# Two attention layers on one core: two denominator columns beside the high half, two masks a head made by ScalarE, E turned one step later, first masks spread over the support stage

### What does this kernel compute?

```python
# layer 0
support = (x @ weight).reshape(N, H, D).transpose(1, 0, 2)
logits = f1 + f2                                  # (H, N, 1) and (H, 1, N)
w = where(logits >= 0, logits, 0.2 * logits)
attn = softmax(where(w * adj != 0, w, -1e30)) * mask
out = (attn @ support) + bias + x @ proj_w + proj_b
x1 = layernorm(x + out)
# layer 1
h = x1 @ edge_w
e = where(adj > 0, h @ h.T, -9e15)
out = adj * (softmax(x1 @ node_w, axis=0) * softmax(e, axis=1)) @ (x1 @ w1) + b1
y = layernorm(x1 + out)
```

### What was edited?

1. `XW` goes from 129 to 130: both denominator columns (the high and the low float16 part) stand beside the high half of the support. Its products have 130 columns, those of the low half 128; the high half's two column sums are added in `denominator`, and the scaling by the key's ratio moves into `add_head` (`unratio`).
2. Of each head's 64 masks, ScalarE makes two (the negative branch of tile 1 of quads 1 and 4) with a Relu; TensorE waits for them by `mask_act`.
3. Layer 1: a chunk of E is turned, unloaded and stored one step later, and ScalarE unloads before it saves.
4. The first signs, edges and masks are made at tiles 13 to 22 of the support instead of 21 to 27, and wait for their own quad of the adjacency alone.

```diff
-XW = DH + 1
+XW = DH + 2
-SIGNS_AT, EDGES_AT, MASKS_AT = (21, 22, 23, 24), (24, 25, 26, 27), (24, 25)
+SIGNS_AT, EDGES_AT, MASKS_AT = (13, 15, 17, 19), (16, 18, 20, 22), (17, 19)
...
+    ACT_QUADS, ACT_TILE = (1, 4), 1
...
-        nc.vector.tensor_scalar(dinv[:], part[:, 0, :, DH], 1e-30, ratio, ALU.max, ALU.mult
-                                ).then_inc(s["den_done"], 1)
+        nc.vector.scalar_tensor_tensor(out=dinv[:], in0=part[:, 0, :, DH], scalar=1e-30, in1=part[:, 0, :, DH + 1],
+                                       op0=ALU.max, op1=ALU.add).then_inc(s["den_done"], 1)
...
-        nc.vector.tensor_tensor(out=ys, in0=part[:, 0, :, 0:DH], in1=ys, op=ALU.add).then_inc(s["y_added"], 1)
+        nc.vector.scalar_tensor_tensor(out=ys, in0=part[:, 0, :, 0:DH], scalar=unratio, in1=ys,
+                                       op0=ALU.mult, op1=ALU.add).then_inc(s["y_added"], 1)
...
                     pe.wait_ge(s["mask_done"], hh * NT + q * 4 + t4 + 1 + MASK0)
+                    if q in ACT_QUADS and t4 == ACT_TILE:
+                        pe.wait_ge(s["mask_act"], hh * len(ACT_QUADS) + ACT_QUADS.index(q) + 1)
...
-                            op = nc.tensor.matmul(slot(h % 2, i), mask[q % 2][:, t4, br, it * P:(it + 1) * P],
-                                                  xs[:, h, bass.ds(q * 4 + t4, 1), br, pt, 0:XW].rearrange(
+                            w = (XW, DH)[pt]
+                            op = nc.tensor.matmul(slot(h % 2, i)[:, 0:w], mask[q % 2][:, t4, br, it * P:(it + 1) * P],
+                                                  xs[:, h, bass.ds(q * 4 + t4, 1), br, pt, 0:w].rearrange(
...
+            def lower_mask(c, h, q):
+
+                tile = q * 4 + ACT_TILE
+                act.wait_ge(s["edge_done"], (c * H + h) * NP + tile // 2 + 1 + EDGE0)
+                act.wait_ge(s["mask_free"], (c * H + h) * NT + tile - 7 + FREE0)
+                nc.scalar.activation(mask[q % 2][:, ACT_TILE, 1, :], sign[q % 2][:, ACT_TILE // 2, ACT_TILE % 2, :],
+                                     ACT.Relu, scale=k.qm[:, 1, h, bass.ds(tile, 1)]).then_inc(s["mask_act"], 1)
...
                         if (c, h, q) > (0, 0, 1):
                             signs(c, h, q)
+                        if q - 1 in ACT_QUADS:
+                            lower_mask(c, h, q - 1)
...
-                for br, op in ((0, ALU.max), (1, ALU.min)):
+                by_act = q in ACT_QUADS and t4 == ACT_TILE
+                for br, op in ((0, ALU.max),) if by_act else ((0, ALU.max), (1, ALU.min)):
...
+    def turned_at(t, i):
+
+        return [step for step in ((t, i - 2), (t - 1, NC - 1)) if step in TURN and (step[0] == t or i == 0)]
+
...
-                    if (t, i - 1) in TURN:
-                        turn(t, i - 1)
+                    for step in turned_at(t, i):
+                        turn(*step)
...
+                    for step in turned_at(t, i):
+                        unload(*step)
                     if (t, i) in TURN:
                         save(t, i)
-                    if (t, i - 1) in TURN:
-                        unload(t, i - 1)
```

More of the change, by code:

```diff
@@ L191, in front @@
     small, bank, ident, f12 = k.small, k.bank, k.ident, k.f12
-    peak, gmax, key_scale, ratio = small[:, 0:5], small[:, 5:10], small[:, 10:11], small[:, 11:12]
+    peak, gmax, key_scale, unratio = small[:, 0:5], small[:, 5:10], small[:, 10:11], small[:, 11:12]
     l1_peak, l1_max = small[:, 12:14], small[:, 14:16]
@@ L215, in front @@
     k.cast = [[sem(f"cast{u}_{i}") for i in range(NK)] for u in range(2)]
-    aT_in = sem("p0_aT_in")
+    k.aT_in = [sem(f"aT_in{i}") for i in range(NQ)]
     scaled, x_high, x_low, mm, y_done, s_hi, s_lo, f_ps, f_done = (sem("p0_" + n) for n in (
@@ L261, in denominators @@
     def denominators(dve, t):
-        slots = k.xs[:].rearrange("p h t a b n -> p h (t a b) n")
-        return nc.vector.tensor_copy(slots[:, :, t * 4:(t + 8) * 4, DH],
-                                     den[:, :, t:t + 8, :].rearrange("p h t c -> p h (t c)"))
+        slots = k.xs[:].rearrange("p h t a b n -> p h (t a) (b n)")
+        return nc.vector.tensor_copy(slots[:, :, t * 2:(t + 8) * 2, DH:DH + 2],
+                                     den[:, :, t:t + 8, :].rearrange("p h t (a b) -> p h (t a) b", a=2))
     k.open_high, k.open_low, k.open_den = high, low, denominators
@@ L292, in turn_quad @@
                 sp.dma_start_transpose(k.aT[:, 4 * q:4 * q + 4, :], bf_dram[0:IC, q * IC:(q + 1) * IC]
-                                       ).then_inc(aT_in, 16)
+                                       ).then_inc(k.aT_in[q], 16)
             load_w(1, pw).then_inc(pw_in, 16)
@@ L325, in _ @@
                 turn_quad(q)
-            sp.wait_ge(aT_in, NT // 4 * 16)
+            for q in range(NQ):
+                sp.wait_ge(k.aT_in[q], 16)
             for i, n in enumerate((NT - LATE, LATE)):
@@ L690, in _ @@
             power_of_two(link, key_scale, gmax[:, 4:5], 16384.0)
-            link(lambda v: v.tensor_scalar(ratio, key_scale, 1.0 / DEN, None, ALU.mult))
+            link(lambda v: v.reciprocal(unratio, key_scale))
+            link(lambda v: v.tensor_scalar(unratio, unratio, DEN, None, ALU.mult))
             finish_y(NT - LATE + 1)
@@ L739, in _ @@
                     pair = EDGES_AT.index(t)
-                    if pair == 0:
-                        dve.wait_ge(aT_in, NT // 4 * 16)
+                    dve.wait_ge(k.aT_in[pair // 2], 16)
                     dve.wait_ge(first_sign, pair + 1)
@@ L812, in attend0 @@
     acc = [bank[0:3], bank[3:6]]
-    ratio = k.small[:, 11:12]
+    unratio = k.small[:, 11:12]
     NP = NT // 2
@@ L826, in attend0 @@
              "y_loaded", "y_final", "y_stored", "sum_done", "den_done", "stat_done", "mv_done",
-             "std_done", "inv_done")
+             "std_done", "inv_done", "mask_act")
     s = {n: sem("a0_" + n) for n in names}
     passed = [sem(f"a0_passed{i}") for i in range(3)]
-    aT_in = [sem(f"a0_aT_in{i}") for i in range(NQ)]
+    aT_in = k.aT_in
     f2_in = k.f2_in
@@ L1059, in signs @@
                     act.wait_ge(s["mask_done"], ((c * H + h) * NP + q * 2 + u - 3) * 2 + MASK0)
+                    if q - 2 in ACT_QUADS and u == ACT_TILE // 2:
+                        act.wait_ge(s["mask_act"], (c * H + h) * len(ACT_QUADS) + ACT_QUADS.index(q - 2) + 1)
                     for j in range(2):
@@ L1116, in edges @@
                     if c:
-                        dve.wait_ge(aT_in[q], c * 16)
+                        dve.wait_ge(aT_in[q], c * 16 + 16)
                 dve.wait_ge(s["sign_done"], pair + 1 + SIGN0)
@@ L1553, in _ @@
                             load_neg(t * NC + j + 4)
-                    if (t, i - 1) in TURN:
-                        store_turned(t, i - 1)
+                    for step in turned_at(t, i):
+                        store_turned(*step)
                     if i % 2 and t:
```

### What does the profiler show before the change?

One profiled execution on the slowest core, in us unless ns is written; L12 is line 12 of the kernel. 1 busy time (PEld: TensorE's weight loads), 2 busy tenths in 40 slices (PEclk: granted clock), 3 DMA queues, 4 the chain that ended last, 5 costly groups with the idle time before them and its releaser, 6 DMA issues. The chain is left out here.

```text
span 2401.4 us, 57899 instructions
## 1 busy us (share of the span) xinstructions
PE 2354.6 (98%) x23701; PEld 1626.4 (68%) x23701; DVE 1628.1 (68%) x4514; ACT 1445.4 (60%) x2520; POOL 262.3 (11%) x337
## 2 busy tenths in 40 slices
PE   6999999999999999999999899999999999999999
PEld 3545999999999999999544455554545444444444
DVE  6688999999999999999754232333344344445563
ACT  3358888888888888889433343444444444444552
POOL 0000000000000000000000111111121112223331
PEclk9999999999999999999999999999999999999999
DMA  8686273636364646423542465556676677888996
GB/s 229 183 151 112 48 116 81 121 81 116 81 116 90 110 101 108 94 54 112 113 112 53 109 145 134 144 143 149 145 166 169 160 176 184 199 215 210 229 238 136
DMA packets 630954, 326.30 MB, mean 136 GB/s; under 512 B 475800, under 2 KB 572832, under 8 KB 628640
## 3 DMA queue, kind: packets, MB, share of 16 engines
q1 hardware_dynamic: 609552, 280.65, 50.2%
q0 software_dynamic: 16896, 33.56, 8.5%
q10 hardware_dynamic: 4240, 8.39, 1.1%
HBM read 182.46 MB, written 91.29 MB: 114 GB/s over the span
## 5 line engine op out<-in xcount | busy, mean ns | idle before, releaser
L1030 PE MATMUL bank<-xs,mask 128*128 128x129 f16 x16384 | 931.6, 220 | 4.5 <-DVEq L1107 3.9
L1030 PEld LDWEIGHTS bank<-xs,mask 128*128 128x128 bf16 x16384 | 931.0, 97 | 5.4 <-DVEq L1107 4.4
L1061 ACT ACTIVATE sign<-f2b,f 128x512 bf16<-128x512 f32 x1016 | 666.3, 722 | 138.0 <-DVE mask L1131 130.5
L1637 PE MATMUL bank<-v,pT 128*128 128x512 f16 x3072 | 688.3, 379 | 0.0
L1131 DVE TENSOR_SCALAR mask<-sign,qm 128x512 bf16<-128x512 bf16 x2040 | 588.6, 346 | 2.1 <-DVEq L1108 0.8
L1637 PEld LDWEIGHTS bank<-v,pT 128*128 128x128 f16 x3072 | 300.1, 98 | 332.3 <-DMA pT<-third_row 0.3
L1610 PE MATMUL bank<-hT 128*128 128x512 f16 (+3 forms) x1728 | 365.4, 361 | 2.3 <-PEq L1232 2.3
L1672 ACT ACTIVATE e_row<-bank 128x512 f32<-128x512 f32 (+2 forms) x136 | 76.0, 559 | 465.8 <-DVE cmax L1740 465.8
L1740 DVE CUSTOM_DVE_ANT_0 pr<-bank,neg 128x512 f32<-128x512 f32 (+3 forms) x144 | 93.0, 646 | 377.1 <-PE bank L1610 376.9
L1121 DVE TENSOR_TENSOR sign<-sign,aT 128x1024 bf16<-128x1024 bf16 x508 | 347.1, 683 | 0.5 <-ACT sign L1061 0.5
L1610 PEld LDWEIGHTS bank<-hT 128*128 128x128 f16 x1728 | 165.7, 98 | 180.4 <-issue 2.8
(11 more groups left out here) (165 smaller groups left out, 1460.2 us busy)
## 6 DMA issues: line engine op xcount, KB each, us to landing
adj_scratch<-in_adj_dram POOLq DMA_DIRECT2D x32, 1024.0 KB, 10.0
neg<-adj_scratch SPq DMA_DIRECT2D x256, 128.0 KB, 2.6
e_scratch<-e_col SPq DMA_DIRECT2D x112, 256.0 KB, 2.4
pr<-e_scratch SPq DMA_DIRECT2D x15, 1024.0 KB, 5.8
y_scratch<-x_in SPq DMA_DIRECT2D x32, 256.0 KB, 3.0
f2b<-f_scratch SPq DMA_DIRECT2D x32, 256.0 KB, 3.2
y<-y_scratch SPq DMA_DIRECT2D x8, 1024.0 KB, 5.7
x_scratch<-y SPq DMA_DIRECT2D x8, 1024.0 KB, 4.3
```

The costliest lines, as they stand in the source:

```text
L1030: op = nc.tensor.matmul(slot(h % 2, i), mask[q % 2][:, t4, br, it * P:(it + 1) * P], xs[:, h, bass.ds(q * 4 + t4, 1), br, pt, 0:XW].rearrange(
L1061: last = nc.scalar.activation(sign[q % 2][:, u, j, :], f2b[:, h % 2, :], ACT.Sign, bias=k.f12[:, h, bass.ds(q * 4 + 2 * u + j, 1)])
L1637: last = nc.tensor.matmul(bank[6 + t % 2][:], pT[:, g // 2, a, g % 2 * 4 + j, :], v[:, b, g * 4 + j, :], start=(g == 0 and j == 0 and a == b),
```

### How fast was the old version?

| | before |
|---|---|
| device time, median of 3 | 2402.55 us (2402.11 to 2403.3) |
| the profiled execution: its time, its span | 2403.17 us, 2401.4 us |
| TensorE busy | 2354.6 us (98%) |
| VectorE busy | 1628.1 us (68%) |
| ScalarE busy | 1445.4 us (60%) |
| products of layer 0 (L1030), 16384 of 129 columns | 931.6 us |
| signs of layer 0 (L1061), 1016 | 666.3 us |
| masks of layer 0 (L1131), 2040 of 128x512 | 588.6 us |
| signs times adjacency (L1121), 508 | 347.1 us |

### What did the forecast say?

TensorE was taken to bound layer 0's attention, with VectorE next; 7 (columns) + 4.5 (head of layer 0) + 6.5 (layer 1 waits) = 18 us gave 2384.5 us, expected between 2377 and 2393.

### Did it help?

New time over old: 0.9971, so close to no change.

The changed kernel takes 2398.23 us (median of 9 runs, 2393.22 to 2399.87) against 2405.16 us (9 runs, 2402.11 to 2408.05): ratio 0.9971, 95% interval 0.9962 to 0.9980. It is 6.9 us faster; 18 were forecast, 2384.5 us.

The account below looks back on a forecast made before the run.

Parts of the forecast that it names:

- the third: Layer 1, first rows: one step more between two turns hides most of TensorE's 8.0 us of unload waits; 6.5 us.
- Later rows gain nothing: Layer 1, rows after the first: the later turn saves no time there; 0 us.
- The columns: Layer 0 attention: products of 130 and 128 columns instead of twice 129 save 5 to 8 us; 7 taken.
- The reason given: Layer 0: 129 columns are paid as 130, so each of 8192 low products saves 1.0 ns, high ones cost nothing more.
- I count nothing for them: Layer 0: ScalarE's negative masks come about 2 us behind VectorE, within the ring's lead of some 6 us; 0 us.
- the way to a slower kernel that was named: Layer 0: ScalarE's two masks late, TensorE waits some 0.8 us twice in each of 32 heads; 2435 us, slower 0.05.
- VectorE would bind next: Layer 0 attention: VectorE, with only 0.8 us of slack in 200, becomes the next bound after TensorE.
- The head of layer 0: Start of layer 0's stage: early masks remove most of TensorE's 3.9 us wait and 1.5 us clock loss; 4.5 us.

### Why was the prediction wrong: the later turn saved little and made new waits?

The prediction gave 18 us in three terms: 7 for cheaper columns in layer 0, 4.5 for the head of that stage, 6.5 for fewer waits of TensorE in layer 1. The kernel got 6.9 us faster, 2405.16 to 2398.23 us. The step that failed is the third: one step more between two turns was to hide 6.5 of the 8.0 us that TensorE waits in layer 1 for ScalarE to unload the turned chunk.

**The main cause.** Layer 1, from its first logit product to its last product with v, was to take 6.5 us less and took 5.8 us more in the profiled executions (1068.2 to 1074.0). Turning E one step later was worth nothing that the runs show, because what it saved in the first rows it lost again from row tile 24 on. Put alone into the kernel before, it gave 2406.45 against 2403.43 us, ratio 1.0005 (0.9995 to 1.0015). In the changed kernel its later rows cost: with the old order restored for row tiles 24 and up and all else kept, the kernel took 2391.52 us (5 executions, 2388.73 to 2393.8), where the changed kernel took 2398.23 (9, 2393.22 to 2399.87). The ratios to the kernel before are 0.9949 (0.9936 to 0.9963) and 0.9971 (0.9962 to 0.9980), and the time from the first logit product to the last product with v fell from 1074.0 to 1067.1 us. With the old order everywhere it took 2395.05 us, ratio 0.9964 (0.9952 to 0.9977), which the totals don't separate from the changed kernel.

**What went wrong with the term.** It asked only how much time TensorE leaves ScalarE between two turns, and not where the later unload lands in ScalarE's own order.
- In the first rows the four waits shrank from 8.0 to 5.5 us, not to about 1.5; the gain was 2.5 us. The longest that is left, 2.16 us, is for an unload that now stands behind an exponential (2.08 us) and a high half (1.05 us). The next, 1.79 us, is for one that ScalarE began only when the store of an earlier turned chunk had landed (ScalarE idle 1.70 us). The two of 0.78 us stand between turns that follow each other directly.
- From row tile 24 on a row has only two computed chunks, so with the later turn no chunk is left beside its turns, and only 2.6 us of products with v stand between the two. There ScalarE does the exponential, the high half, a table load (1.28 us) and a square root before the unload, which the old order put ahead of them. TensorE stood 1.03 us in each of three row tiles, 3.1 in all.
- "Later rows gain nothing" was said; that they can lose was not looked at. Behind those rows, in the changed kernel against the kernel before, the load of a row's stored E was issued 8.5 us after the row's first logit product (2257.8 to 2266.3) instead of 7.0 us (2264.2 to 2271.2), for the next row 8.7 instead of 6.2, and TensorE waited 2.5 us for `pT` in the last ones. With the old order from tile 24 those waits were 0. With the old order everywhere 0.5 us was left, and with the later turn in the slower kernel of before 0.2, so this part needs both the later turn and an early TensorE; how its 2.5 us divide isn't settled.
- Each wait costs 0.16 us more than its idle time, as the last product before it is booked with its 0.38 us and not with the pace of 0.22. So the six new waits cost 3.1 + 2.5 + 1.0 = 6.6 of the 6.9 us between the changed kernel and the one with the old order from tile 24.
- In the profiled execution 1.6 us more were lost to TensorE's clock at the start of layer 1. That isn't the change's: the same fall came with the columns alone, whose layer 1 is that of the kernel before (last section).

The natural rival, that the last rows run on a loop of their own (in the changed kernel the last loads of E are issued 23.8 to 25.3 us apart, at a DMA share of about 0.9) and give back any earlier gain, is out: with the old order from tile 24, TensorE reached row tile 28 11.5 us earlier than in the kernel before and waited for no `pT`.

**The columns: right, 7 forecast.** Each product took 56.27 ns instead of 56.67 on the mean (3554 instead of 3529 in 200 us), 6.5 us over 16384, and the stage 7.2 us less. The reason given held too: with 130 columns in all products the pace was 3530 in 200 us, that of 129. The 129th column costs as much as the 129th and 130th together, so the 128 of the low half cost 2 x 56.27 - 56.67 = 55.87 ns, 0.8 less than 129, and the 130 of the high half nothing more. The forecast had 1.0 from a run of twelve, 0.83 us, which is read to 0.01 us, or 0.9 ns a product: the row couldn't tell 1.0 from 0.8. The Trainium skill, TensorE: Matmul & The Clock Gate, section "Wait — 56ns, not 53.3ns?", gives N / 2.4 GHz plus about 2.5 ns for a product in a warm stream. That makes, as estimates, 55.8 ns at 128 and 56.7 at 130, with which the traces agree (55.87 and 56.67); at 129 it would be 56.25, and here the measured 56.67 decides.

**ScalarE's two masks a head: "I count nothing for them" undersold them.** The masks that ScalarE makes in VectorE's place did not come late (TensorE waited once for one, 0.2 us), so the way to a slower kernel that was named didn't occur. But they are what lets the columns pay: with the columns alone VectorE was busy 199.4 of 200 us (in the changed kernel 197.8 to 198.3), the pace fell back from 1780 to 1768 products in 100 us once VectorE's lead was used up, the stage gained 1.9 us instead of 7.2, and the kernel took 2402.73 against 2403.43 us. The prediction had said that VectorE would bind next, and that is what was seen. The masks weren't run without the early first masks; VectorE's slack lasts through the stage, where a lead gained at its head would be used up.

**The head of layer 0: mostly right, 4.5 forecast.** Making the first masks earlier was to take most of TensorE's wait there and of the fall of its clock after it. The wait fell from 3.9 to 0.5 us, and the clock stayed at 1.00 where it had been 0.94. But of the 1.5 us that this was to give, 1.4 went into a new wait for masks, 16 us into the stage: about 3.5 us in all. In both kernels VectorE starts the stage's masks 0.3 us behind TensorE's first product, and TensorE, no longer slowed, caught up with them. In the profiled execution 1.8 of these us don't show, as its support stage began at 140.6 us instead of 138.8; in two other runs with the same front stage it began at 138.5 and 139.2.

### What carries over to other kernels?

When a step is moved later to give an engine room, read that engine's own queue at the new place, and in the stretch where the steps are shortest: the work that used to follow the step may now stand before it. A gain on the bounding engine is only worth the slack of the next: here TensorE's products could be 0.7% cheaper, and of the 7.2 us in that stage only 1.9 came until VectorE was relieved. Before padding or trimming a matmul's columns, time the odd count beside its even neighbours: here 129 was paid as 130.

### What did the runs show of the hardware?

- A product of 129 columns costs as much as one of 130: 56.7 ns each (3529 and 3530 in 200 us).
- A wait of TensorE of 2 to 3 us is sometimes followed by a stretch at a granted clock of 0.50 (1.2 GHz) and sometimes not, in the same place. After the 2.3 us ahead of the first logits, 24 products took 5.34 us in the kernel before and 7.03 with the columns alone, whose layer 1 is the same; 36 took 7.93 us with the later turn alone and 9.49 in the changed kernel. After 3.0 us of waiting for the unload, four transposes and twelve products took 3.1 us in the kernel before and 6.0 with the old order everywhere. That is 1.6 to 3 us each time, so differences of that size in layer 1 can't be read from one profiled execution.

The rows of the kernel before, the columns alone, the later turn alone and the changed kernel:

```profile
1327.25 5.34 PE L1610 MATMUL bank<-hT 128*128 128x512 f16 x24 [2.31 <-PEq L1232]
```
```profile
1327.44 7.03 PE L1613 MATMUL bank<-hT 128*128 128x512 f16 x24 [2.31 <-PEq L1235]
```
```profile
1330.48 7.93 PE L1614 MATMUL bank<-hT 128*128 128x512 f16 x36 [2.32 <-PEq L1232]
```
```profile
1318.07 9.49 PE L1634 MATMUL bank<-hT 128*128 128x512 f16 x36 [2.32 <-PEq L1252]
```

- The square root behind ScalarE's table load began 1.30 us after the load did (2174.85 to 2176.15 in the kernel before). The Trainium skill, ScalarE: Activation LUTs, section "What ACT_TABLE_LOAD costs", has about 1283 ns for the load, which agrees, and a drain of 1380 ns more for a switch. No such time stands between these two, nor ahead of the load, which began 0.01 us after the end of the high half before it; here the measurement decides.
